# An earlier projection of the batch three ahead, and the split of the score maxima on GpSimd

### What is the reference?

```python
mod = (_silu(L0_c) @ L0_wmod).reshape(16, 6, 1, -1)
sa, ca, ga, sb, cb, gb = (mod[:, j] for j in range(6))
# ga, gb: sign kept, magnitude at least 0.25
h = _layernorm(x) * (1 + ca) + sa
q = (h @ w_q.T).reshape(b, s, H, HD)      # k, v alike; H = 16, HD = 8
q, k = _apply_rope(q, cos, sin), _apply_rope(k, cos, sin)
att = softmax(einsum('bqhd,bkhd->bhqk', q, k) / sqrt(HD))
x = x + ga * (einsum('bhqk,bkhd->bqhd', att, v).reshape(b, s, E) @ w_o.T)
h = _layernorm(x) * (1 + cb) + sb
x = x + gb * ffn(h)                       # 256 -> 512 -> 512 -> 128, weights +1 or -1
```

### Which lines change?

Three things move. TensorE transposes and projects batch b+3 at head steps 4 and 5 instead of 7 and 8, ScalarE normalises and modulates it at 2 and 4 instead of 4 and 7, and VectorE multiplies it by the rotation table at step 5 instead of 8. The projection of the values stays at step 11. The split of the maxima of b+1 leaves VectorE, where it followed the rotation multiply of step 8, and goes to GpSimd, ahead of the rotation of b+3; its two casts become additions of a tensor of zeros. For the first batch it stands behind all of GpSimd's preparation; for the last two it stands among the gate weights and the first feed-forward norms.

```diff
-PE_AT = dict(values=(4, 6, 8, 9, 13, 15), turn_x=7, qk=8, v=11, turn_max=11, turn_y0=3, turn_y1=7, turn_y_back=10, out=15)
-ACT_AT = dict(normalise=4, modulate=7, copy_v=13, copy_ot0=9, copy_ot1=1, copy_mt=11, copy_yt=10)
+PE_AT = dict(values=(4, 6, 8, 9, 13, 15), turn_x=4, qk=5, v=11, turn_max=11, turn_y0=3, turn_y1=7, turn_y_back=10, out=15)
+ACT_AT = dict(normalise=2, modulate=4, copy_v=13, copy_ot0=9, copy_ot1=1, copy_mt=11, copy_yt=10)
 FIRST_AT = dict(turn=2, blocks=(6, 7, 10, 11))
-DVE_AT = dict(y0=4, y1=7, turn=8, split=8, add=15)
+DVE_AT = dict(y0=4, y1=7, turn=5, add=15)
...
+            def split_max(b):
+                wait(pool, max_ready, b.count(HEADS, HEADS))
+                wait(pool, mT_ready, b.count(1, 0))
+                if b.known == 0:
+                    pool.wait_ge(npart_set, 2)
+                nm = NMAX[:, b.pair]
+                part = NPART[:, :, :].rearrange("p t (a c n) -> p t a c n", a=2, c=SLOTS)
+                pool.tensor_tensor(part[:, :, :, 0, :], nm, NZERO[:, :, :, :], ALU.add).then_inc(mpart_step, 1)
+                wait(pool, mpart_step, b.count(3, 1))
+                pool.tensor_tensor(NREST[:, :, :, :], nm, part[:, :, :, 0, :], ALU.subtract).then_inc(mpart_step, 1)
+                wait(pool, mpart_step, b.count(3, 2))
+                pool.tensor_tensor(part[:, :, :, 1, :], NREST[:, :, :, :], NZERO[:, :, :, :], ALU.add).then_inc(mpart_step, 1)
+                wait(pool, mpart_step, b.count(3, 3))
+                pool.tensor_tensor(part[:, :, :, 2, :], NREST[:, :, :, :], part[:, :, :, 1, :],
+                                   ALU.subtract).then_inc(mparts_ready, 1)
...
                 if b.plus(4).exists():
                     layer_norm(b.plus(4))
+                if b.plus(1).exists():
+                    split_max(b.plus(1))
                 if b.plus(3).exists():
                     rotate_and_split(b.plus(3))
...
             layer_norm(Batch(0, 3))
+            split_max(Batch(0, 0))
             iteration(Batch(0, 0))
...
             gate_weights(Batch(0, 12))
+            split_max(Batch(0, 14))
             gate_weights(Batch(0, 13))
             f_norm(0)
+            split_max(Batch(0, 15))
             gate_weights(Batch(0, 14))
...
-                    if b.plus(1).exists() and h == DVE_AT["split"]:
-                        split_max(b.plus(1))
```

More of the change, by code:

```diff
@@ L119, in adaln_block @@
         NREST = sb("NREST", [LANES, TILES, 2, HEADS // 2])
+        NZERO = sb("NZERO", [LANES, TILES, 2, HEADS // 2])
         NPART = sb("NPART", [LANES, TILES, LANES], bf16)
@@ L407, in _ @@
             pool.memset(NPART[:, :, :], 0.0).then_inc(npart_set, 1)
+            pool.memset(NZERO[:, :, :, :], 0.0).then_inc(npart_set, 1)
             constants(1)
@@ L711, in maximum @@
                                   negate=True).then_inc(max_ready, 1)
[L713 to L727, removed]
             def normalise_y(b, t):
@@ L929, in _ @@
                 maximum(Batch(0, 0), n)
-            split_max(Batch(0, 0))
             for h in range(LEAD):
```

### What did one profiled run look like?

The page is one execution under the profiler, slowest core; times in us unless marked ns, Lnnn a source line. Parts: engine busy times, 40 slices in busy tenths (PEclk is TensorE's granted clock), DMA queues, the critical chain, the costliest instruction groups (busy, mean ns, idle before and its releaser), DMA issues.

```text
span 393.7 us, 9061 instructions
## 1 busy us (share of the span) xinstructions
PE 355.6 (90%) x2937; PEld 197.3 (50%) x2937; DVE 303.7 (77%) x693; ACT 241.7 (61%) x479; POOL 152.8 (39%) x221
## 2 busy tenths in 40 slices
PE   3664898989999999999899999798999999999995
PEld 3531333444444444444345444233458888888883
DVE  2699876889898898898898898988355667766652
ACT  3200375767886887887687887668664455454542
POOL 7648116174373472572562661801302112222100
PEclk9966578999999999999999999979999999999998
DMA  6917102331341332332332323300000000000001
GB/s 186 280 48 209 35 16 67 76 89 48 99 100 35 96 84 60 93 81 66 95 83 66 90 71 85 82 7 6 5 0 2 27 27 0 27 27 27 27 12 43
DMA packets 39533, 25.31 MB, mean 64 GB/s; under 512 B 4032, under 2 KB 39120, under 8 KB 39376
## 3 DMA queue, kind: packets, MB, share of 16 engines
q1 hardware_dynamic: 39504, 24.93, 24.0%
HBM read 4.99 MB, written 2.11 MB: 18 GB/s over the span
## 4 chain that ended last, share of the span: by engine, by line
PE 56%; issue 12%; POOL 9%; DVE 8%; DMA 5%; ACT 5%; SPq 3%; ACTq 0%; POOLq 0%; DVEq 0%
PE OT L1060 9%; PE S L1048 9%; PE S L1165 8%; PE S L1166 8%; PE S L1025 3%; DVE NMAX L710 3%; PE PB L1072 3%; DMA ST<-QKP 3%; ACT PT L512 2%; PE S L1155 2%; PE PB L1174 2%; SPq L280 2%; POOL QKP L379 2%; PE PA L1003 2%; PE PB L1175 2%
## 5 line engine op out<-in xcount | busy, mean ns | idle before, releaser
L512 ACT ACTIVATE PT<-S 128x512 f32<-128x512 f32 x256 | 145.8, 597 | 50.8 <-PE S L1048 48.5
L710 DVE TENSOR_REDUCE NMAX<-S 128x2 f32<-128x512 f32 x256 | 164.2, 686 | 13.1 <-PE S L1025 11.1
L1025 PE MATMUL S<-ST 64*128 64x256 bf16 x512 | 98.4, 291 | 7.8 <-DVE NMAX L710 3.9
L1048 PE MATMUL S<-ST 64*128 64x256 bf16 x512 | 93.7, 282 | 6.3 <-DMA ST<-MROW 3.8
L1060 PE MATMUL OT<-PT,VS 128*32 128x256 f32 x1024 | 83.7, 401 | 0.5 <-ACT PT L512 0.5
L1048 PEld LDWEIGHTS S<-ST 64*128 64x128 bf16 x512 | 32.4, 96 | 76.0 <-issue 40.3
L840 DVE SCALAR_TENSOR_TENSOR LO<-S,HI 128x512 fp32r<-128x512 f32 x64 | 41.7, 687 | 34.8 <-ACT HI L588 33.9
L588 ACT ACTIVATE HI<-S 128x512 fp32r<-128x512 f32 x60 | 32.9, 605 | 37.8 <-PE S L1166 37.8
L352 POOL TENSOR_TENSOR QK<-TURNED,SWAPPED 128x512 f32<-128x512 f32 x13 | 16.5, 1273 | 100.8 <-DMA SWAPPED<-TURNED 100.8
L1165 PE MATMUL S<-HI,W 128*128 128x512 f32 x128 | 51.6, 403 | 0.0
L1166 PE MATMUL S<-LO,W 128*128 128x512 f32 x128 | 50.4, 394 | 0.0
(11 more groups left out here) (117 smaller groups left out, 459.8 us busy)
## 6 DMA issues: line engine op xcount, KB each, us to landing
ST<-QKP SPq DMA_DIRECT2D x96, 128.0 KB, 2.5
SWAPPED<-TURNED SPq DMA_DIRECT2D x52, 64.0 KB, 2.0
out<-OUT SPq DMA_DIRECT2D x8, 256.0 KB, 2.1
X<-in_x SPq DMA_DIRECT2D x1, 1024.0 KB, 8.3
GA<-gate_rows SPq DMA_DIRECT2D x1, 1024.0 KB, 5.1
ST<-MROW SPq DMA_DIRECT2D x16, 64.0 KB, 2.0
ST<-NOROW SPq DMA_DIRECT2D x12, 64.0 KB, 2.1
ROPE<-in_rope SPq DMA_DIRECT2D x1, 512.0 KB, 5.3
```

Of the source, the lines that this page charges most:

```text
L512: act.activation(PT[:, h % (2 * QUAD), :, :], S2[h % 2][:, :, :], ACT.Exp).then_inc(exp_ready, 1)
L710: dve.tensor_reduce(NMAX[:, b.pair, :, h % 2, h // 2], S1[s1_bank(h)][:, :, :], AX.X, ALU.max, negate=True).then_inc(max_ready, 1)
L1025: ins = pe.matmul(S1[s1_bank(h)][:, t, :], rows[:, 0, t * LANES:(t + 1) * LANES], rows[:, 1, :], start=True, stop=True)
L1048: ins = pe.matmul(S2[h % 2][:, t, :], rows[:, 1, t * LANES:(t + 1) * LANES], rows[:, 0, :], start=True, stop=True)
```

### How long did it take before?

| | before |
|---|---|
| median of 3 runs | 393.4 us (391.92 to 397.38) |
| the profiled execution | 395.45 us, span 393.7 us |
| PE busy | 355.6 us (90%) |
| VectorE (DVE) busy | 303.7 us (77%) |
| ScalarE (ACT) busy | 241.7 us (61%) |
| GpSimd (POOL) busy | 152.8 us (39%) |
| granted TensorE clock, mean | 0.949 of full speed |

### Faster or slower?

The edit cost 2.3% of the run time.

The changed kernel took 403.06 us (median of 4 runs, 402.91 to 403.89); the kernel before, run beside it, 393.55 us. The ratio is 1.0232, with a 95% interval of 1.0156 to 1.0307; between the medians it is 9.5 us slower.

The account below looks back on a forecast made before the run. It took PE and VectorE, both about nine tenths busy, as held back by waits for each other and two DMAs. Terms: 6 + 4 + 1 - 2 - 2 = 7 us off 393.4, forecast 386.5 us, range 380.5 to 392.5.

Parts of the forecast that it names:

- the cost of the earlier projection: TensorE's projection of batch b+3, three steps earlier: claimed to start the stack some 2.7 us earlier, with no cost counted.
- Relief of VectorE: Four split instructions taken off VectorE, 0.8 us per period, 12 us over 15 iterations: half counted, 6 us of gain.
- Waits for the stack gone: PE's waits for the stack of batch b+3, 3.9 us in all, should go: counted as 4 us of gain.
- Row of maxima: Swap DMAs no longer queue just ahead of the row of maxima: 1 us of its 3.8 us of waits gained.
- The rotation multiply keeps its wait of 0.9 us: VectorE's 0.9 us before the rotation multiply stays, because the multiply still follows its projection directly.
- The late first split: At the start, the first split waits for GpSimd until 41.3 us, delaying TensorE's transpose: about 2 us lost once.
- Freed waits that overlap: Some of the waits freed in the attention iterations overlap: 2 us taken off the gain.
- The way to the other side: Normalise at step 2 starves shifted scores, split late for step 11's transpose: 0.6 us per iteration, 402 us; slower by over 2%: 0.08.

### Why was the prediction wrong?

It forecast 386.5 us, 7 us faster, with a range of 380.5 to 392.5; measured were 403.06 us against 393.55 us.

A "period" below is the time from one batch to the next, the mean of nine; it went from 15.27 to 16.03 us. The "value product" is TensorE's product of the exponentials with the values, the "stack" the six DMAs that write the rotated queries and keys to where the scores read them.

**The main cause, and the step that failed: the prediction put the cost of the earlier projection at nothing.** It let the projection start three steps earlier and counted only what that saves. But the earlier projection makes TensorE wait twice per batch for ScalarE. (1) ScalarE, working in order, does normalise after step 2, so its 0.87 us stand ahead of the exponential of head 3; the value product of step 4 needs that exponential and waits 0.75 us. (2) The projection at step 5 has no value product ahead of it, as it had at step 8, to cover ScalarE's modulation of 0.56 us, and waits 0.46 us. With the earlier projection alone, the split left on VectorE, the kernel took 401.57 us (ratio 1.0156) and a batch 16.06 us. With normalise one step later and the projection behind the value product of step 6 in the changed kernel, a batch took 14.90 us and the kernel 389.74 us, 1% faster than before the change. Each of the two repairs alone took 0.57 and 0.52 us from the period of 16.03 us, and both together 1.13 us. Over the 12 to 13 batches that are projected in the iterations this is an estimate of 14 us of loss where the prediction had none.

**Relief of VectorE, counted as 6 us of gain: this step failed too.** The prediction took TensorE, ScalarE and VectorE for about equally full and gave VectorE's 12 us half their size. They were not: between 72.5 and 210 us of the kernel before TensorE was busy for 95% of the time, VectorE for 90%, ScalarE for 78%. TensorE's order of work and its waits set the period. With the split alone on GpSimd the kernel took 397.7 us beside 395.63 us: no gain, and VectorE's wait for scores rose from 8.5 to 16.4 us. With projection, modulation and rotation two steps earlier than before the change and normalise at step 3, so that neither wait on ScalarE arises, the period was 14.89 us with the splits on either engine. Work of 0.35 to 0.41 us per batch put on VectorE there lengthened the period by 0.30 us: VectorE was nearly at its limit, and yet its relief gained nothing. The Trainium skill says of matmuls, in "Trainium Kernel Development and Optimization", section Performance Expectations, that their busy time is a poor measure of how close a kernel is to its limit, since they are pipelined. These traces show only that the busy time said little of the change: it was 354.5 us after and 355.6 us before, while the span grew by 8.4 us, and only the waits showed what changed.

**Waits for the stack gone, counted as 4 us: right, if anything too small.** TensorE's waits for the stack fell from 3.9 us to nothing. The iteration in which the kernel before stood longest for it, 2.28 us, became 3.1 us shorter and the one behind it 0.9 us; the granted clock had fallen from 1.00 to 0.50 behind that wait. An earlier start is worth having: moved by two steps instead of three, with the split left on VectorE, it gave 388.53 us (ratio 0.9837), about 6 us. That is more than the stack: the waits for the row of maxima fell from 3.8 to 1.3 us there, and the 2.2 us that the shifted scores waited for exponentials, because normalise stood at step 4, are gone.

**Row of maxima, 1 us of gain: right in size.** TensorE's waits for it went from 3.8 to 2.3 us. It is the earlier projection that gained them (1.9 us with it alone); with the split alone on GpSimd they rose to 4.8 us.

**The rotation multiply keeps its wait of 0.9 us: right.** It was 9.9 us in 12 batches, 10.8 us before.

**The late first split, counted as 2 us of loss: right in kind, a little too large.** GpSimd began it at 41.15 us; ScalarE's first exponentials began at 47.01 instead of 45.40 us, 1.6 us later. GpSimd's four instructions take 0.24 to 0.25 us each where VectorE's took 0.17 to 0.19 us. The Trainium skill, "GPSIMD Engine Reference", section 3.1, gives GpSimd about twice VectorE's time for a long elementwise addition. The trace roughly agrees for the longest form that both engines have here, the addition of 128x512 for the rotation of the first batches: 1.26 us on GpSimd against 0.69 us on VectorE; for the small form of the split the ratio is only 0.24 to 0.19 us. With the split alone and the first one put back on VectorE the ratio to the kernel before fell from 1.0044 to 1.0012, which is within the noise of the two.

**Freed waits that overlap, 2 us taken off: not tested by itself.** The stack and the row of maxima were counted as 5 us together, and the version moved by two steps gained about 6 us, so nothing calls for this term.

**The way to the other side: its time was near, by luck.** The prediction named it in part: normalise at step 2 delays the shifted scores, and the split on GpSimd comes late for the transpose, 402 us together. Normalise did do half of the harm, but through the value product and not the scores; the late split did not, since TensorE waited for it 0.2 us in all between 60 and 275 us; and the uncovered modulation was not seen at all. The chance given to slower by over 2% was 0.08. The order of ScalarE's list and the step numbers of the value products, both in the code before, show what each now waits for.

In sum, by the copy of the values at step 13: 2.3 us lost by the end of the first iteration, 1.6 of them by the late first split; 10.0 us in the next 12, about 0.8 us for each batch (over the nine periods the two waits of together 1.13 us, less the 0.37 us by which a batch of the repaired kernel is shorter than one of the kernel before, make 0.76 us); about 4 us won back in the last two iterations, where the kernel before stood longest for the stack and then ran at the lower clock.

### What carries over to other kernels?

When a helper step is moved to another slot of an in-order schedule, check two things per engine: what it now stands ahead of, and what used to stand between it and its consumer. Here the move was worth 6 us at two steps and cost 6 us at three, for the sake of one exponential and one value product.

Work taken off an engine gains only if that engine alone sets the period. Adding work does not test this: here 0.35 to 0.41 us more cost 0.30 us, and 0.8 us less gained nothing. What tests it is to take the work away, and to look at whether the engine's own waits just grow.

### What did the runs show of the hardware that was not expected?

VectorE's first cast of the maxima, 128x32, took 2.15 us in the kernel before, where the same instruction takes 0.17 us later on. VectorE's timeline:

```profile
37.92 2.15 DVE L720 CAST NPART<-NMAX 128x32 bf16<-128x32 f32 x1
40.11 0.19 DVE L722 TENSOR_TENSOR NREST<-NMAX,NPART 128x32 f32<-128x32 f32 x1
```

and GpSimd's beside it:

```profile
37.20 0.95 POOL L398 MEMSET ST<- 128x1024 f32 x1
38.09 0.95 POOL L399 MEMSET ST<- 128x1024 f32 x1
38.98 0.31 POOL L421 MEMSET NOROW<- 128x256 bf16 x1
39.23 0.71 POOL L333 MEMSET VS<- 128x736 f32 x1
39.89 0.15 POOL L334 MEMSET VS<- 128x32 f32 x1
```

The cast ended at 40.07 us, just after the last of GpSimd's memsets (40.04 us). It took 2.15 to 2.16 us in all other runs with the first split on VectorE but one. With the earlier projection alone it was 1.41 us, from 37.98 to 39.39 us, and there ended where one memset ends (39.36 us) and the next begins (39.30 us); the split's second cast then took 0.42 us instead of 0.20 and ended at 40.07 us, when the next memset had ended (40.04 us). The Trainium skill, "SBUF — State Buffer", section SBUF: two separate sides, says that a GpSimd instruction and a VectorE instruction in one of its two-port modes cannot use the pair of ports that they share at the same time: the one that starts first holds it whole and the other waits. The trace does not show the mode of the cast. The times fit the rule only if back-to-back memsets keep the pair several times in a row, for four of them began while the cast was under way. No run took the memsets away, so the cause was not tried. Whatever it is, it took 2 us (2.15 less 0.17) of the lead that the first split has on VectorE.

Small instructions of VectorE that need each other's results cost far more than such that do not. The four instructions of the split, 0.17 to 0.19 us each and each waiting for the one ahead, held VectorE for 0.81 us; four additions of the same size, 0.18 to 0.19 us each and independent of each other, were through in 0.49 us and pushed the next instruction back by 0.35 to 0.41 us.
